# Three VectorE operations in other places: a convolution step, the input's low parts and one fc2 read

### What does this kernel compute?

```python
# state-space block
x_proj, z = split(x @ W_in + b_in)
x_conv = causal depthwise conv(x_proj, 4 taps) + conv_b
h = tanh(x_t @ A + h);  y_t = h @ C.T + Dp * x_t        # 1024 steps in time
x = layernorm(x + (sigmoid(z) * y) @ W_out + b_out)
# feed-forward block, weights are integers with one scale per 128 inputs and output column
h = layernorm(x) * gamma + beta
z = silu(h @ dequant(fc1) + fc1_bias) @ dequant(fc2) + fc2_bias
out = layernorm(x + (x + 0.5 * z))
```

### Which lines change?

Three things change in VectorE's order, and with them one operation goes from ScalarE to VectorE. In steps 4 to 8, which have two convolution operations each, these stood in the places i = 0 and i = 2 of the step, and now stand in i = 2 and i = 3. The low parts of the next input stood one step behind the high parts (steps 15 and 17, i = 1 and 2), and now stand in the same step (14 and 16, i = 2 and 3). Of fc2's four reads of block 0 (step 2), the one of m = 1 is now made by VectorE, as that of m = 0 was already.

```diff
 def conv_in_a(s, i):
     a, n = 2 * CONV_B + sum(CONV_A.get(q, 0) for q in range(s)), CONV_A.get(s, 0)
-    return [(q // 8, q // 2 % 4, q % 2) for q in range(a + (n * i + 3) // 4, a + (n * (i + 1) + 3) // 4)]
+    return [(q // 8, q // 2 % 4, q % 2) for q in range(a, a + n) if i == KD - n + q - a]

 def on_dve(k, m):
     if k == 0:
-        return m == 0
+        return m < 2
     return m < 2 or (m == 2 and k >= ACT_K)
...
                         for half in range(2):
-                            if R.has_next and s == R.prep[half] + 1 and i in (1, 2):
-                                x_lo(R.r + 1, R.slot_m, 2 * half + i - 1)
+                            if R.has_next and s == R.prep[half] and i >= 2:
+                                x_lo(R.r + 1, R.slot_m, 2 * half + i - 2)
```

### What does the profiler show before the change?

One profiled execution on the slowest core, in us unless ns is written; L12 is line 12 of the kernel. 1 busy time (PEld: TensorE's weight loads), 2 busy tenths in 40 slices (PEclk: granted clock), 3 DMA queues, 4 the chain that ended last, 5 costly groups with the idle time before them and its releaser, 6 DMA issues.

```text
span 2229.2 us, 32110 instructions
## 1 busy us (share of the span) xinstructions
PE 2099.5 (94%) x10112; PEld 940.0 (42%) x10112; DVE 1785.5 (80%) x2781; ACT 1622.8 (73%) x3220; POOL 1231.9 (55%) x975
## 2 busy tenths in 40 slices
PE   7689999999999999999999999999999999998976
PEld 3233444444444444444444444444444444444432
DVE  7667787988878788787888879788797888876777
ACT  5466877778787777877777777777877777777565
POOL 0416646375563747647375564647646375664746
PEclk9899999999999999999999999999999999999989
DMA  5300101000000100101000010100101000000000
GB/s 208 142 10 1 39 1 48 10 29 29 20 31 9 44 14 20 38 1 48 10 29 29 20 39 1 48 10 23 36 8 41 10 29 29 20 20 1 39 15 24
DMA packets 14824, 68.14 MB, mean 31 GB/s; under 512 B 1936, under 2 KB 2576, under 8 KB 9408
## 3 DMA queue, kind: packets, MB, share of 16 engines
q1 hardware_dynamic: 14656, 66.10, 8.4%
HBM read 49.32 MB, written 16.78 MB: 30 GB/s over the span
## 4 chain that ended last, share of the span: by engine, by line
PE 75%; issue 9%; DVE 8%; ACT 5%; POOL 2%; DMA 1%; DVEq 0%; ACTq 0%; POOLq 0%; SPq 0%
PE work L1254 9%; PE work L1131 8%; PE work L1132 8%; PE work L1133 8%; PE work L1255 8%; PE work L1242 8%; PE work L1243 7%; PE acc L1131 4%; PE acc L1132 4%; PE acc L1133 4%; DVE ffn_tmp L873 3%; DVE zT L893 2%; PE acc L1190 1%; PE work L1273 1%; PE work L1284 1%
## 5 line engine op out<-in xcount | busy, mean ns | idle before, releaser
L873 DVE SCALAR_TENSOR_TENSOR ffn_tmp<-work,par,ffn_tmp 128x512 f32<-128x512 f32 x768 | 572.7, 746 | 147.5 <-PE work L1243 121.0
L1061 POOL TENSOR_TENSOR zT<-zT,tmp 128x512 f32<-128x512 f32 x416 | 542.8, 1316 | 174.3 <-ACT tmp L541 169.9
L1054 POOL TENSOR_TENSOR f_ring<-ffn_tmp,f_ring 128x512 f16<-128x512 f32 x256 | 317.9, 1242 | 471.2 <-ACT f_ring L526 471.2
L893 DVE SCALAR_TENSOR_TENSOR zT<-work,par,zT 128x512 f32<-128x512 f32 x544 | 404.6, 745 | 182.7 <-PE work L1255 182.5
L541 ACT ACTIVATE tmp<-work,par 128x512 f32<-128x512 f32 x416 | 284.3, 684 | 252.5 <-PE work L1255 251.7
L1254 PE MATMUL work<-f_ring,q 128*128 128x512 f16 x1024 | 390.0, 381 | 32.7 <-DVE ffn_tmp L873 15.7
L1242 PE MATMUL work<-nT,q 128*128 128x512 f16 x1024 | 390.0, 381 | 15.3 <-ACT zT L534 8.3
L1131 PE MATMUL work<-xT_ring,win 128*128 128x512 f16 x992 | 376.8, 380 | 21.7 <-DVE win L775 13.5
L1243 PE MATMUL work<-nT,q 128*128 128x512 f16 x1024 | 389.2, 380 | 0.0
L1255 PE MATMUL work<-f_ring,q 128*128 128x512 f16 x1024 | 388.1, 379 | 0.0
L1133 PE MATMUL work<-xT_ring,win 128*128 128x512 f16 x992 | 376.5, 379 | 0.0
(11 more groups left out here) (104 smaller groups left out, 2827.4 us busy)
## 6 DMA issues: line engine op xcount, KB each, us to landing
xr<-x_dram SPq DMA_DIRECT2D x16, 1024.0 KB, 4.9
out_dram<-x1b SPq DMA_DIRECT2D x15, 1024.0 KB, 3.8
conv_acc<-xT_dram SPq DMA_DIRECT2D x28, 512.0 KB, 3.7
x1b<-q_dram SPq DMA_DIRECT2D x4, 1024.0 KB, 5.5
ffn_tmp<-q_dram SPq DMA_DIRECT2D x4, 1024.0 KB, 4.8
x1b<-win_dram SPq DMA_DIRECT2D x2, 1024.0 KB, 7.9
ffn_tmp<-win_dram SPq DMA_DIRECT2D x2, 1024.0 KB, 8.7
xr<-xT_dram SPq DMA_DIRECT2D x2, 512.0 KB, 4.8
```

What stands on the lines that cost most here:

```text
L873: nc.vector.scalar_tensor_tensor(fa[:, s % 2, :], bank(c, "fc1", (s, g))[:, :], col(COL_S1 + KD * s + g), fa[:, s % 2, :], ALU.mult, ALU.a ...
L893: nc.vector.scalar_tensor_tensor(zT[:, m, :], src[:, :], scale, zT[:, m, :], ALU.mult, ALU.add).then_inc(s_zd, 1)
L1054: nc.gpsimd.tensor_tensor(f_ring[:, s % 3, 1, :], fs[:, s % 2, :], f_ring[:, s % 3, 0, :], ALU.subtract).then_inc(s_flo, 1)
L1061: nc.gpsimd.tensor_tensor(zT[:, m, :], zT[:, m, :], tmp[:, m - 2, :], ALU.add).then_inc(s_zp, 1)
```

### What were the times without the change?

| | before |
|---|---|
| median of 3 runs | 2231.83 us (2231.83 to 2232.36) |
| profiled execution, its time | 2231.0 us |
| its span in the profile | 2229.2 us |
| TensorE (PE) busy | 2099.5 us, 94% |
| VectorE (DVE) busy | 1785.5 us, 80% |
| ScalarE (ACT) busy | 1622.8 us, 73% |
| GpSimd (POOL) busy | 1231.9 us, 55% |
| mean granted TensorE clock | 0.987 |

### What was predicted before the run?

TensorE was taken to bound the steady rounds; convolution -17, low parts -3 and fc2 read +5 gave -15, with 3 us more off for ScalarE waits at the round's end: 2214 us, range 2204 to 2229.

### Did it help?

The kernel needs nearly the same time, 0.26% less.

| | before | changed kernel |
|---|---|---|
| median, 12 runs each | 2232.01 us | 2226.5 us (2225.38 to 2228.32) |
| ratio to before, 95% interval | | 0.9974 (0.9965 to 0.9983) |
| profiled span | 2229.2 us | 2224.7 us |

The change makes the kernel faster by 5.5 us, a quarter of a per cent, where 18 us were forecast.

What follows compares the result with a forecast made beforehand.

Steps and rivals of the forecast that it cites:

- 3 us from the low parts: Round's end and step 14: 10.1 us of input-projection stall won, 7 us given back in step 14, net 3 saved.
- 3 us from ScalarE's waits at the round's end: Round's end: 3 us more off for ScalarE waits, added after the other terms summed to -15.
- 5 us for the fc2 read: Step 2: VectorE takes about 0.7 us more, so an fc2 product starts about 0.35 us later, 15 times: 5 us lost.
- the convolution's term: Steps 5 to 7: fc1 reads come a convolution earlier; stalls worth 22.6 us, 17 credited because of the next step's first read.
- the forecast's strongest rival: Moved convolution delays next step's first reads as long; steps 2 and 14 cost 12 us: about 2237 us; slower given 0.09.
- step 14 would lose 7 us: Step 14: a low part of up to 0.89 us before an fc1 read costs about 0.5 us, 14 times.
- end-of-round stall: Round's end: the next round's input projection waits for the low parts, 12 times; worth 10.1 us.

### Why the forecast had the right sign and three times the size

Forecast were 18 us off: 17 us from the convolution, 3 us from the low parts, 3 us from ScalarE's waits at the round's end, less 5 us for the fc2 read. Measured were 5.5 us (2226.5 us, ratio 0.9974). That this lies inside the range of 2204 to 2229 us doesn't bear the sum out: one wait was put at nothing, and the other terms were off by a few us each. The stalls named below are taken from 13 rounds of each trace, by start times: the start of a matmul, less the start of the one before it, less the usual 0.216 us.

**The main cause: the convolution has a consumer that was not looked at.** The step that failed is the convolution's term. It priced the move by the reads that the operation delayed where it stood and those that it would delay where it went, and put TensorE's own wait for the convolution's result at nothing; that wait measured 20.2 us in 13 rounds. At the end of step 8 TensorE projects u from all eight convolved blocks, so it needs the convolution's last operation, and the change moves just that one behind VectorE's last fc1 read of step 8, and behind the gate too. VectorE and TensorE at that point, in the changed kernel's timelines (L812 is the convolution's last operation, L919 the gate, L1273 the projection of u):

```profile
1013.07 0.74 DVE L812 SCALAR_TENSOR_TENSOR xp<-xp,par,conv_acc 128x512 f32<-128x512 f32 x1
1013.72 0.68 DVE L919 SCALAR_TENSOR_TENSOR gy<-gth,gy 128x512 f32<-128x512 f32 x1
1014.33 0.74 DVE L873 SCALAR_TENSOR_TENSOR ffn_tmp<-work,par,ffn_tmp 128x512 f32<-128x512 f32 x1
1014.99 0.74 DVE L812 SCALAR_TENSOR_TENSOR xp<-xp,par,conv_acc 128x512 f32<-128x512 f32 x1
```

```profile
1013.92 0.38 PE L1255 MATMUL work<-f_ring,q 128*128 128x512 f16 x1
1015.78 1.92 PE L1273 MATMUL work<-xp,a_sb 128*32 128x512 f32 x16 [1.49 <-DVE xp L812]
```

TensorE makes the step's last product and then stands until the convolution ends at 1015.73. That is 1.64 us in each round, 20.2 us more in 13 rounds than before. With the convolution moved alone it was there in the same size. With the two convolution operations of step 8 put back into their old places and all else changed, the kernel took 2213.1 us, 13.4 us less than the changed kernel, although the old stall of step 8 came back (7.1 us).

**The convolution's gain: right in mechanism, too small in size.** The forecast valued the stalls at 22.6 us from the listed waits and kept 17, because the moved operation now stands before the next step's first read. That cost nothing, neither the 5.6 us that were kept back for it nor as much as was gained, as the forecast's strongest rival had it: with the convolution moved alone, the waits for VectorE's fc1 reads fell from 43 to 2, and the stalls by start times from 43.1 to 14.7 us. The list doesn't hold the shorter stalls (0.30 us by start times in steps 4 and 6), which went too. The term should have been about -28.4 + 20.2 = -8 us; the convolution alone measured 9.9 us off (2222.5 us). A good half of the missing 12 us is this term.

**The low parts: 3 us saved, as forecast, but 3 us more at the round's end were not.** With the low parts moved alone the kernel took 2229.4 us, 3.1 us off. The forecast said that step 14 would lose 7 us; the stalls behind fc1 reads grew by only 3.6 us. What it didn't see is step 16: there the low parts stand in front of VectorE's fc2 reads, and TensorE waited 0.92 us a round for these, 11.1 us in 13 rounds. In the changed kernel VectorE's timeline shows it, two low parts (L780) in 2.35 us and the fc2 reads (L893) behind them:

```profile
1066.21 0.75 DVE L893 SCALAR_TENSOR_TENSOR zT<-work,par,zT 128x512 f32<-128x512 f32 x1 [0.33 <-PE work L1255]
1066.88 2.35 DVE L780 TENSOR_TENSOR xT_ring<-conv_acc,xT_ring 128x512 f16<-128x512 f32 x2
1069.15 2.06 DVE L893 SCALAR_TENSOR_TENSOR zT<-work,par,zT 128x512 f32<-128x512 f32 x3
```

```profile
1069.95 0.39 PE L1254 MATMUL work<-f_ring,q 128*128 128x512 f16 x1 [0.76 <-DVE zT L893]
```

The first of the two low parts took 0.68 us, the second 1.75 us, in every round from the second on; the last section comes back to this. That new wait also swallows the 3 us credited for ScalarE: ScalarE's wait did go, but in its place TensorE waits for VectorE as long. With only the second pair of low parts moved, ScalarE's 0.52 us and VectorE's 0.44 us stand side by side; with both pairs moved, VectorE's alone is 0.92 us. The end-of-round stall itself was a matter of one place in VectorE's order. With both of the round's last two low parts before its last fc2 read, in the old step, on top of a kernel whose convolution operations were fitted too (2205.5 us), it went without anything in exchange, for 12.6 us.

**The fc2 read: forecast 5 us lost, measured 7.1 us (2239.6 us with it alone).** The reasoning holds, and the stalls that it adds, 4.5 us in 13 rounds, fit it; the 2 us beyond them fall outside these rounds and stay open. VectorE makes the extra read, then the residual, and only then the fc1 read that TensorE needs; in the changed kernel that read ends at 976.57 and the product starts at 976.62.

```profile
975.83 0.74 DVE L873 SCALAR_TENSOR_TENSOR ffn_tmp<-work,par,ffn_tmp 128x512 f32<-128x512 f32 x1
```

```profile
976.62 0.39 PE L1254 MATMUL work<-f_ring,q 128*128 128x512 f16 x1 [0.65 <-DVE ffn_tmp L873]
```

With the residual and its statistics put behind the fc1 reads, the read gained 3.2 us instead (2228.1 us).

### What carries over to other kernels?

Before an operation is moved to a later place in an engine's order, list everyone who waits for its result, not only those whom it delayed where it stood: here one consumer, once a round, took back 20 us of 28 in 13 rounds. Place such operations by slack: late enough to let the reads that hold PSUM banks pass, early enough for the first consumer. With each of these moves fitted to both sides, this kernel came to 2190.9 us, 1.8% below the one before. A wait at the top of a list may hide a second one that ends nearly as late; price its removal by the next waiter. And price an operation by its time at the place where it stands: here 1.31 to 1.74 us at the head of a step, 0.73 to 0.75 us in the middle.

### What did the hardware show that was not expected?

The time of a convolution operation that reads two tensors in SBUF depends on what GpSimd is doing when it starts. Between 300 and 1990 us of the kernel before, VectorE ran 196 operations of L808, the convolution's middle taps. The 26 that began while a GpSimd operation was running, all at the head of a step, took 1.31 to 1.74 us; the other 170 took 0.73 to 0.75 us. VectorE's fc1 reads (L873), which take one input from PSUM, took 0.73 to 0.75 us in either case. VectorE's timeline of before shows both kinds in one step (start, duration):

```profile
1007.97 1.73 DVE L808 SCALAR_TENSOR_TENSOR conv_acc<-xp,par,conv_acc 128x512 f32<-128x512 f32 x1
...
1010.94 0.73 DVE L873 SCALAR_TENSOR_TENSOR ffn_tmp<-work,par,ffn_tmp 128x512 f32<-128x512 f32 x1
1011.60 0.73 DVE L808 SCALAR_TENSOR_TENSOR conv_acc<-xp,par,conv_acc 128x512 f32<-128x512 f32 x1
```

GpSimd's timeline of the same step:

```profile
1007.87 1.28 POOL L1067 TENSOR_TENSOR gy<-gth,gy 128x512 f32<-128x512 f32 x1
1009.10 1.61 POOL L1054 TENSOR_TENSOR f_ring<-ffn_tmp,f_ring 128x512 f16<-128x512 f32 x1
1011.82 1.65 POOL L1061 TENSOR_TENSOR zT<-zT,tmp 128x512 f32<-128x512 f32 x1 [1.11 <-ACT tmp L541]
```

The long one began 0.10 us after GpSimd's gate product (L1067) and ran beside it. The short one began 0.22 us before GpSimd's add into zT (L1061), and there it was GpSimd that took long, 1.65 us against 1.32 us on average. Over the whole kernel L808 takes 842 ns on average before, 788 ns with the convolution moved alone and 782 ns in the changed kernel, and GpSimd's low part of silu (L1054) 1242, 1183 and 1159 ns. So the move shortened work on both engines.

This bears on the stalls. In one round of before, the early convolution operations of steps 4 to 8 took 0.33 to 0.99 us longer than the later ones of the same steps, in each step more than the stall behind them (0.30 to 0.72 us). That of step 5 (L803), which reads one tensor alone, is among them with 1.46 us against 0.53, so it isn't only operations with two. An estimate from these numbers: the lengthening alone could account for these stalls, without the operation's usual time. The new stall in step 16 is of the same kind: the second low part there took 1.75 us, where it began 0.08 us after GpSimd's add, and the first, which began before it, 0.68 us.

```profile
1067.40 1.27 POOL L1061 TENSOR_TENSOR zT<-zT,tmp 128x512 f32<-128x512 f32 x1 [1.28 <-ACT tmp L541]
```

The difference of 1.07 us is more than the 0.92 us for which TensorE waited. The Trainium skill, GPSIMD Engine Reference, section 1 (Specifications), says that GpSimd's SBUF interfaces are shared with VectorE and contend with VectorE instructions that have two SBUF inputs. The rows agree with that. No run here took GpSimd's work away, so contention as the cause is argued from which operation began first, and not shown.
